# Shift and first products ahead of turned z on TensorE, sum copied ahead of turned x, queries ahead of second keys

## The diff under test

On TensorE the shift and the first products of a chunk go ahead of the transposes of z, and the product that adds x goes behind them; the shift now opens the PSUM group. Queries go ahead of second keys. On ScalarE the copy of the sum goes ahead of the turned x in every turn, and the tangents of the second keys of chunk c+1, which were taken at the end of turn c, are taken in turn c+1 between the copy of rows and the turned z.

```diff
             def queries(q):
                 if q == 0:
                     keep_going(3)
+                wait(pe, s_M, q)
+                pe.matmul(ps_q[:, :], wT[:, 1, :], hT[:, q % 3, :, :].rearrange("p s l -> p (s l)"),
+                          start=True, stop=True).then_inc(s_qp, 1)
                 wait(pe, s_S2, q)
                 pe.matmul(ps_k2[:, :], wT[:, 2, :], hT[:, q % 3, :, :].rearrange("p s l -> p (s l)"),
                           start=True, stop=True).then_inc(s_k2p, 1)
-                wait(pe, s_M, q)
-                pe.matmul(ps_q[:, :], wT[:, 1, :], hT[:, q % 3, :, :].rearrange("p s l -> p (s l)"),
-                          start=True, stop=True).then_inc(s_qp, 1)
...
-                if in_a(z):
-                    turn_z(z)
                 if in_a(c):
                     wait(pe, s_x1, c)
...
-                    pe.matmul(ps_proj[:, :], ident[:, :], x_in[:, c % XR, :, :].rearrange("p t d -> p (t d)"),
-                              start=True, stop=False)
                     pe.matmul(ps_proj[:, :].rearrange("p (s t d) -> p s t d", s=CS, t=L // P), ones_bf[0:3, :],
                               shift_in[:, CS * c:CS * c + CS, :].unsqueeze(2).to_broadcast([3, CS, L // P, D]),
-                              start=False, stop=False)
-                if in_a(z):
-                    logits(z)
-                    turn_back(z)
-                if in_a(c):
+                              start=True, stop=False)
                     pe.wait_ge(s_Oar, c + 1)
                     pe.wait_ge(s_wg, c + 1)
                     for t in range(CN):
                         s, l = t * P // L, t * P % L
                         pe.matmul(ps_proj[:, t * P:(t + 1) * P], Oar[:, c % 2, s, l:l + P], wg[:, CS * c + s, :],
                                   start=False, stop=False)
+                if in_a(z):
+                    turn_z(z)
+                if in_a(c):
+                    pe.matmul(ps_proj[:, :], ident[:, :], x_in[:, c % XR, :, :].rearrange("p t d -> p (t d)"),
+                              start=False, stop=False)
+                if in_a(z):
+                    logits(z)
+                    turn_back(z)
                 if in_a(n):
                     keys(n)
...
             for c in range(-2, NC):
                 n, q, z, y, o = c + 2, c + 1, c - 3, c - 2, c - 1
                 i = c + 4
-                if c == NC - 1:
+                if in_a(o):
                     sum_of(o)
                 if in_a(n) and n != 1:
                     turned_x(n)
...
-                if in_a(o) and c < NC - 1:
-                    sum_of(o)
                 if in_a(z - 1):
                     rows_of(z - 1)
+                if in_a(c) and c > 0:
+                    tanh_k2(c)
                 if in_a(z):
                     turned_z(z)
...
                 if in_a(q) and q > 0:
-                    tanh_k2(q)
                     tanh_q(q)
```

## The program it belongs to

```python
K  = exp(h @ Wk1.T + bk1)
S  = cumsum(K * h) / (cumsum(K) + 1e-6)
Q  = sigmoid(h @ Wq1.T + bq1)
O_ar = S * Q
E  = [0, h[1:] - O_ar[:-1]]
K2 = sigmoid(0.02 * (([0, h[:-1]]) @ Wk2.T + bk2) / sqrt(128))
S2 = cumsum(K2 * E)
O_ma = S2 * [0, q_activation(Q)[:-1]]
x  = x + ga * ((O_ar + O_ma) @ Wproj.T + bproj)
z  = layernorm(x) * (1 + cb) + sb
e  = argmax(z @ centroids.T)                 # one expert for each token
x  = x + gb * (z + relu(ln_e(z) @ W1[e] + b1[e]) @ W2[e] + b2[e])
```

## The kernel as it stood

| | us | share of the span |
|---|---|---|
| time, median of 3 runs | 325.15 (324.83 to 325.54) | |
| profiled execution, its own time | 325.7 | |
| its span | 323.8 | |
| TensorE matmul busy | 287.5 | 89% |
| TensorE weight load busy | 232.8 | 72% |
| VectorE busy | 253.1 | 78% |
| ScalarE busy | 244.9 | 76% |
| GpSimd busy | 238.7 | 74% |

### Its profile

The page is one execution under the profiler, slowest core; times in us unless marked ns, Lnnn a source line. Parts: engine busy times, 40 slices in busy tenths (PEclk is TensorE's granted clock), DMA queues, the critical chain, the costliest instruction groups (busy, mean ns, idle before and its releaser), DMA issues.

```text
span 323.8 us, 7874 instructions
## 1 busy us (share of the span) xinstructions
PE 287.5 (89%) x1909; PEld 232.8 (72%) x1909; DVE 253.1 (78%) x653; ACT 244.9 (76%) x538; POOL 238.7 (74%) x371
## 2 busy tenths in 40 slices
PE   8777889988989999897999999999999999999920
PEld 7554456656656666664789998999999999989920
DVE  4898988999999998989974687887665567777740
ACT  2978979999999999998879656766777776766600
POOL 7985455588888978888578878788888775655770
PEclk9999979999999999999999999999999999999985
DMA  7332288635558967444398889694887777787200
GB/s 215 101 106 85 79 217 227 177 96 182 174 183 203 223 196 217 117 124 155 115 291 263 266 272 353 213 290 147 286 246 224 216 232 227 227 224 234 90 18 0
DMA packets 49427, 60.84 MB, mean 188 GB/s; under 512 B 5558, under 2 KB 38096, under 8 KB 49380
## 3 DMA queue, kind: packets, MB, share of 16 engines
q1 hardware_dynamic: 42806, 43.11, 47.7%
q0 software_dynamic: 6368, 16.82, 14.3%
q10 hardware_dynamic: 208, 0.41, 0.4%
HBM read 39.90 MB, written 20.87 MB: 188 GB/s over the span
## 4 chain that ended last, share of the span: by engine, by line
PE 57%; POOL 20%; issue 10%; DVE 5%; ACT 4%; POOLq 1%; ACTq 1%; DVEq 0%
PE bank L863 18%; PE bank L835 13%; POOL expert_rows L543 9%; PE bank L839 6%; POOL zz L506 5%; POOL xh L498 4%; PE bank L848 2%; PE bank L705 2%; PE bank L728 2%; PE bank L645 2%; PE bank L784 2%; PE bank L749 2%; PE bank L756 2%; PE bank L799 2%; PE bank L759 2%
## 5 line engine op out<-in xcount | busy, mean ns | idle before, releaser
L618 POOL DMA_INDIRECT out_dram<-shared,ids x71 | 73.2, 1031 | 29.9 <-issue 12.8
L543 POOL DMA_INDIRECT expert_rows<-rows,slots x64 | 67.0, 1047 | 15.8 <-issue 15.6
L863 PE MATMUL bank<-w_all,shared 128*128 x568 | 69.1, 275 | 0.0
L863 PEld LDWEIGHTS bank<-w_all,shared 128*128 128x128 f32 x568 | 66.2, 192 | 0.0
L1063 ACT ACTIVATE shared<-bank,par 128x256 f32<-128x256 f32 x100 | 41.0, 471 | 17.6 <-PE bank L835 17.5
L835 PE MATMUL bank<-shared,early 128*128 128x256 f32 x200 | 48.0, 383 | 0.2 <-ACT shared L1086 0.2
L506 POOL TENSOR_SCALAR zz<-rows,negm,rstd 128x128 f32<-128x128 f32 x64 | 32.4, 517 | 17.4 <-ACT rstd L1040 13.6
L1520 DVE TENSOR_TENSOR shared<-bank,b_bc 128x256 f32<-128x256 f32 (+1 forms) x42 | 14.9, 369 | 32.4 <-PE bank L863 31.4
L835 PEld LDWEIGHTS bank<-shared,early 128*128 128x128 f32 x200 | 36.0, 190 | 4.7 <-ACT shared L1086 0.4
L498 POOL TENSOR_SCALAR xh<-x_in,negm,rstd 128x128 f32<-128x128 f32 x64 | 29.0, 465 | 5.3 <-DVE negm L1269 3.9
L1070 ACT ACTIVATE shared<-bank,par 128x128 f32<-128x128 f32 x64 | 18.9, 370 | 13.1 <-PE bank L839 13.1
(11 more groups left out here) (216 smaller groups left out, 661.7 us busy)
## 6 DMA issues: line engine op xcount, KB each, us to landing
early<-in_L_ffn_W_dram SPq DMA_DIRECT2D x25, 256.0 KB
x_in<-expert_rows SPq DMA_DIRECT2D x15, 385.0 KB, 4.3
rows<-in_L_ffn_W_dram SPq DMA_DIRECT2D x21, 256.0 KB
x_in<-in_L_attn_x_dram SPq DMA_DIRECT2D x16, 256.0 KB, 3.6
rows<-gates_rows SPq DMA_DIRECT2D x32, 128.0 KB, 5.3
full<-expert_rows SPq DMA_DIRECT2D x10, 385.0 KB, 5.0
expert_rows<-pad_rows SPq DMA_DIRECT2D x9, 385.0 KB
full<-expert_rows SPq DMA_DIRECT2D x11, 192.5 KB, 2.8
```

What stands on the lines that cost most here:

```text
L543: pool.indirect_dma_start(rows_dram, bass.IndirectOffsetOnAxis(ap=slots[:, c * CN + t:c * CN + t + 1], axis=0), rows[:, c % RR, t, :], Non ...
L618: pool.indirect_dma_start(out_rows, bass.IndirectOffsetOnAxis(ap=ids[:, u % IR, t:t + 1], axis=0), u_sb[:, k, t, :], None, bounds_check=T - 1,
L863: mm = pe.matmul(out_at(o, t), hid[:, k, f, t * P:(t + 1) * P], of_expert(w2_all, e, f * D, (f + 1) * D), start=(f == 0), stop=(f == FC - 1))
```

## Expected

No engine was taken as full; the path from Mp through second keys and tangents to the turned z was to bound it. +3.4 us over chunks plus 1 to 2 at the handover, taken as +3.5: 328.6 us, range 322.5 to 331.5.

## Timing with the edit

Change in run time: +1.0%.

The changed kernel takes 1.0103 times as long as the kernel before (95% interval 1.0067 to 1.0139). On the 325.15 us of before that is 328.5 us (327.3 to 329.7): slower, by about 3.4 us.

What follows compares the result with a forecast made beforehand.

Steps and rivals of the forecast that it cites:

- Slower by about 3.5 us: Whole kernel: 328.6 us predicted, +3.5 us in all since VectorE may recover some; chance of slower 0.68.
- Fills TensorE's wait for the turned x with the shift and the first products: On TensorE in each chunk: the moved shift and first products occupy its wait for the turned x, no work added.
- Copying the sum first takes out ScalarE's wait for the turned x: On ScalarE in nearly every chunk: the 0.37 us wait for TensorE's last transposes, ahead of the turned x, disappears.
- Second keys move onto the path between Mp (VectorE's last result of a chunk) and the last products: On TensorE behind Mp: second keys follow queries 0.86 later, last products end at 131.55, sum copy starts 0.1 later.
- Tangents, 0.57, ahead of the turned z on the path: On ScalarE behind the sum copy: moved tangents add 0.57 (0.65 less overlap), so the turned z comes 0.67 later.
- Handover, 1 to 2 us by estimate: On the final chain: transposes of z stand behind last sum, shift and first products (0.89); estimated +1 to 2 us.
- Over ten chunks, +3.4 us: Chunk loop: the turned z's 0.67 delay, counted once in two chunks over some ten chunks, gives +3.4 us.
- The other side: ScalarE fills up, and 3.6 us are won: VectorE reaches Mp early, TensorE never waits, ScalarE's 3.6 us in nine chunks are won: 321.5 us; chance of faster 0.25.

## Afterwards

### Why the prediction was right in size and right only in part on the cause

The main cause, as the runs show it: the change puts the first products (those of O_ar, which VectorE makes from the ratio of its running sums) ahead of the transposes of z on TensorE. They wait for O_ar, and the shift ahead of them for the copied sum, so the turned z, and the logarithm and inverse behind it on ScalarE that the next O_ar needs, now wait for them. That loop alone takes 9.48 us a chunk where the kernel before took 9.35, and second keys behind the queries stretch it to 9.78 in every chunk with ranks (every second one). With second keys put back ahead of the queries every chunk took 9.48, and the kernel 1.0070 times as long as before (1.0024 to 1.0116). With the first products then put behind the transposes of z, and nothing else moved, a chunk took 9.04, and the kernel was faster than before, 0.9852 of its time (0.9802 to 0.9901), although the moved sum and the moved tangents stayed.

The old place of the first products, behind the logits, is no way out by itself: with the products in the order of before and the rest as changed, the kernel took 1.0109 (1.0061 to 1.0157). What holds the chunk then is much the loop of the kernel before. There the timeline goes from the turned x (131.50 us) over the transposes of z and the turned z through all that TensorE does from the logits to the transposes of x, and to the next turned x at 140.84, 9.34 us later. The moved tangents stand in that loop, ahead of the turned z. So each half of the change is slower by itself, by another loop.

Point by point:

- **Slower by about 3.5 us.** Held: 1.0103 (1.0067 to 1.0139) of 325.15 us is 328.5 us, and 328.6 were forecast. That it came so close is in part luck: the chunks cost less than forecast, the handover somewhat more, and the sum of the terms, 4.4 to 5.4 us, had been trimmed to 3.5.
- **"Fills TensorE's wait for the turned x with the shift and the first products".** This is the step that failed. It took the moved work as free within a chunk because TensorE stood idle there (7.9 us in nine chunks between 60 and 150 us), and did not ask what the moved work itself waits for, nor what stands behind it. The changed kernel's trace has the first products waiting for O_ar and the transposes of z behind them: 9.48 us a chunk. One place further on, while ScalarE makes the turned z, with second keys put back too, a chunk took 9.04 us.
- **Copying the sum first takes out ScalarE's wait for the turned x.** The wait is gone, but in the changed kernel ScalarE now stands 2.8 us in nine chunks in front of the sum. That the move is worth something shows where the products stay as before and queries and tangents are moved: with the sum copied first as well, the kernel went from 1.0293 (1.0245 to 1.0342) to 1.0109 (1.0061 to 1.0157), and most chunks from 9.92 to 9.49 us.
- **Second keys move onto the path between Mp (VectorE's last result of a chunk) and the last products.** Right in kind: TensorE stands in front of the queries in nine chunks between 60 and 150 us, 10.8 us of weight-load idle time, and Mp, queries, second keys, last products are on the chain. One reading under it was wrong: second keys did not run while Mp was being made. In the chunk that was read they start at 128.25 and Mp is done at 128.53; the queries at 129.11 and the last products at 129.97 follow without a pause, so TensorE's own work, second keys included, already set the last products. Wrong in size: 0.67 in two chunks was forecast, 0.1 of it from a sum copy that starts later than the turned x had and 0.57 from the tangents. Two chunks grew by 0.56 (9.48 + 9.78 against 2 x 9.35), and putting second keys back took 0.30 of that away.
- **Tangents, 0.57, ahead of the turned z on the path.** Not in the changed kernel, where the turned z waits for the transposes of z, in half of the chunks for 0.4 to 0.5 us, and the tangents lie in that gap. With all else equal (products and sum moved, second keys first) chunks took 9.48 us with the tangents there and 9.60 with them in their old place. It is the term of the half change: with queries and tangents moved alone, and the products left, the chunk grew by exactly 0.57, from 9.35 to 9.92, and the kernel took 1.0293 times as long (1.0245 to 1.0342). The other half, the products and the sum moved alone, took 1.0118 (1.0070 to 1.0166), much like the whole.
- **Handover, 1 to 2 us by estimate, trimmed in the sum.** Somewhat more: the turned z of the last turn came 4.63 us behind its chunk's ratio instead of 2.55, +2.08. With the transposes of z put ahead in that one turn it was 3.61, so about half is the order of the products there, as forecast. The other half goes with queries and tangents, which moved alone give the same 3.61.
- **Over ten chunks, +3.4 us.** Mis-sized: the ten chunks ahead of the handover grew by 1.75 us (96.48 against 94.73; two chunks of the kernel before, 9.90 and 10.06 us, are longer than its others). The ten chunks and the handover split the loss about evenly, where the forecast gave most of it to the chunks.
- **The other side: ScalarE fills up, and 3.6 us are won.** It did not come with this change, as TensorE does wait for Mp. With second keys first and the first products behind the transposes of z it did, though weight loads still stood 5.6 us for Mp there: ScalarE was busy for 87.40 of 90 us instead of 85.69, and 1.5% were won, about 4.8 us of 325.15.

Open is what each of these two moves is worth by itself. Putting second keys back moved the ratio from 1.0103 to 1.0070, with overlapping intervals, and the first products then moved it to 0.9852; the first products behind the transposes of z with second keys still behind the queries was not run.

The Trainium skill (Perfetto Trace Analysis, Optimization Strategy) advises to find the gaps of the busiest engine and what they wait for, and to make that start sooner. The traces here bear on it so: ScalarE's gap in front of the turned x, 3.6 us in nine chunks, was closed, and new ones opened on the same engine (2.8 us in front of the sum, 2.2 us in front of the turned z), so that its busy time from 60 to 150 us fell from 85.69 to 83.85 us.

### What to carry to other kernels

Work that is moved into an engine's idle time is free only if what it waits for is there and nothing that others wait for stands behind it; read both off the trace before counting the gap as won. In a loop over several engines, list the cycles of waits that the new order closes, and how many turns each spans, and compare each with the time of a turn today: here small edits gave chunks of 9.35, 9.48, 9.60 and 9.92 us, and of 9.48 and 9.78 in turn, and the traces show another cycle behind most of them, or the same one with one step more in it (9.35 and 9.92). Of the three places that were tried for the first products the best, with second keys first, was the gap of the engine that already stood still for somebody else, between the transposes of z and the logits.

### What the runs showed of the hardware

With queries and tangents moved alone, one chunk of the profiled execution took 12.15 us instead of 9.92. The windows of its trace, with the granted clock behind the busy times:

```profile
106.00:110.00 4.00, 2.95 (x23) 1.82 (x24) 3.66 (x10) 3.98 (x8) 3.69 (x6) 1.00 0.95 268
110.00:114.00 4.00, 4.00 (x23) 3.44 (x23) 3.25 (x6) 3.47 (x6) 3.08 (x5) 0.65 0.75 122
```

TensorE was busy for 2.95 of 4 us, and in the next 4 us the granted clock is 0.65 on average, between its two levels (1.2 and 2.4 GHz); the first products took 1.88 us there instead of 1.06, and the keys 1.91 instead of 1.02. The chunk is 2.2 us longer than its neighbours; 0.55 of that the kernel before has in the same place too (9.90 against 9.35), and the rest is about what those two lost, 1.7 us. A like stretch of the same trace, 118 to 122 us, with TensorE busy for 2.49 of 4 us, was not followed by a fall: the granted clock is 1.00 from 122 to 126 us. How often the fall comes was not measured.

The two table loads of ScalarE in a chunk, 1.28 us each, lie on the loop through O_ar, 2.56 of its 9.48 us, and on the one of 9.60; the loop with the tangents in it that takes 9.92 us does not hold them. The Trainium skill (ScalarE: Activation LUTs, What ACT_TABLE_LOAD costs) gives 1283 ns for a load, which these traces show, and about 1380 ns of drain besides, which they don't, and here the measurement decides: in the changed kernel's chain the turned z ends at 128.91, the load runs from 128.93 to 130.21, and the logarithm starts at 130.22.
